# Eight attention heads: two small weight copies move from GpSimd to a DMA and to ScalarE

### What is the reference?

```python
def gat_layer(x, graph, W, b):
    h = x @ W
    s = jnp.einsum('bnd,bmd->bnm', h, h) * graph
    s = jnp.where(s == 0.0, NEG_INF, s)
    a = jax.nn.softmax(s, axis=2)
    return jnp.einsum('bnm,bmd->bnd', a, h) + b
heads = jax.vmap(lambda W, b: gat_layer(flow_x, graph, W, b))(Wh, bh)
...
x = jax.nn.leaky_relu(cat, negative_slope=0.01)
out = gat_layer(x, graph, W_out, b_out)
```

### What does the change do?

The copy to `w_now` becomes a DMA on the queue of SyncE, issued ahead of the two spreads of the pass; its semaphore now rises by 16 for each pass. The copy to `m_now` becomes an ACT Copy behind `v_part`, which has by then waited for the product with the old factor. GpSimd keeps the addition to `proj` and the leaky additions.

```diff
                 def head_out(pe, slot, p, use, half):
-                    pe.wait_ge(w_ok, p + 1)
+                    pe.wait_ge(w_ok, 16 * p + 1)
...
                 @block.sync
                 def _(sp):
                     sp.wait_ge(att.start_ok, 5)
-                    with sp.Fori(0, PASSES // 2) as i:
-                        for s in range(2):
-                            p = 2 * i + s
-                            for half in range(2):
-                                spread(sp, s, half, 2 * p + half + 1, 2 * p + half + 1, p + 1)
+                    sp.wait_ge(w_ok, 1)
+                    with sp.Fori(0, B) as b:
+                        for i, turning in pairs(sp):
+                            for s in range(2):
+                                p = H * b + 2 * i + s
+                                at = base(b, i, s, turning)
+                                wait_apart(sp, misc_used, at + 1)
+                                sp.dma_start(w_now[:, s], w_heads[:, (2 * i + s) % H, :]).then_inc(w_ok, 16)
+                                for half in range(2):
+                                    spread(sp, s, half, 2 * p + half + 1, 2 * p + half + 1, p + 1)
                     for half in range(2):
                         sp.wait_ge(rows_ok[half], 16 * PASSES + 1)
+                    sp.wait_ge(w_ok, 16 * PASSES + 1)
...
                                     if q == 0:
                                         v_part(a, at + V, 1 - s)
+                                        nc.scalar.activation(m_now[:], m_pair[:, (2 * i + s + 2) % H], ACT.Copy)\
+                                            .then_inc(m_ok, 1)
...
                                 wait_apart(pool, misc_used, at + 1)
-                                nc.gpsimd.tensor_copy(w_now[:, s], w_heads[:, (2 * i + s) % H, :]).then_inc(w_ok, 1)
                                 slot = (H * b + 2 * i + s + H - 2) // H
                                 nc.gpsimd.tensor_tensor(proj[:, slot, :], proj[:, slot, :], part[:], ALU.add)\
                                     .then_inc(proj_ok, 1)
-                                wait_apart(pool, misc_ok, at + V + 1)
-                                nc.gpsimd.tensor_copy(m_now[:], m_pair[:, (2 * i + s + 2) % H]).then_inc(m_ok, 1)
                                 leaky(pool, at + late(CAT[0], turning), 0)
```

More of the change, by code:

```diff
@@ L1450, in _ @@
                                 at = base(b, i, s, turning)
+                                slot = (H * b + 2 * i + s + H - 2) // H
                                 wait_apart(pool, misc_used, at + 1)
-                                nc.gpsimd.tensor_copy(w_now[:, s], w_heads[:, (2 * i + s) % H, :]).then_inc(w_ok, 1)
-                                slot = (H * b + 2 * i + s + H - 2) // H
                                 nc.gpsimd.tensor_tensor(proj[:, slot, :], proj[:, slot, :], part[:], ALU.add)\
                                     .then_inc(proj_ok, 1)
-                                wait_apart(pool, misc_ok, at + V + 1)
-                                nc.gpsimd.tensor_copy(m_now[:], m_pair[:, (2 * i + s + 2) % H]).then_inc(m_ok, 1)
                                 leaky(pool, at + late(CAT[0], turning), 0)
```

### What did one profiled run look like?

How to read it: one execution, slowest core, us unless ns; L and a number is a source line. 1 busy time by engine, 2 the same in 40 slices (tenths; PEclk the granted TensorE clock), 3 DMA queues, 4 the chain that set the end, 5 groups by cost and what they waited for, 6 DMA issues and landing times. The chain is left out here.

```text
span 2589.8 us, 46889 instructions
## 1 busy us (share of the span) xinstructions
PE 2380.8 (92%) x14471; PEld 1511.9 (58%) x14471; DVE 2210.5 (85%) x3335; ACT 1855.2 (72%) x3479; POOL 691.4 (27%) x674
## 2 busy tenths in 40 slices
PE   4989976999999999999999999999999997999399
PEld 3779965555555555555555555555555553555277
DVE  5337747999999999999999999999999996999622
ACT  4436643887887888888888788778888875888453
POOL 1027832222122222222221222312222232454300
PEclk9989987999999999999999999999999998999799
DMA  4022100010110111110110110011101101000001
GB/s 117 0 41 50 42 9 25 17 21 21 20 22 19 22 21 21 22 21 17 22 22 21 22 22 21 17 22 21 21 22 22 21 18 45 1 0 0 0 1 33
DMA packets 93741, 58.38 MB, mean 23 GB/s; under 512 B 73448, under 2 KB 74992, under 8 KB 93424
## 3 DMA queue, kind: packets, MB, share of 16 engines
q1 hardware_dynamic: 93552, 56.06, 10.1%
HBM read 44.24 MB, written 4.46 MB: 19 GB/s over the span
## 5 line engine op out<-in xcount | busy, mean ns | idle before, releaser
L1119 PEld LDWEIGHTS turnedh<-ident,scoreh 128*128 128x128 f32 x4096 | 455.3, 141 | 322.7 <-issue 204.3
L1162 ACT ACTIVATE scoreh<-scoreh,lowh 128x1024 f32<-128x1024 f32 x514 | 595.7, 1159 | 64.3 <-DVE lowh L1149 64.3
L1149 DVE CUSTOM_DVE_ANT_0 scoreh<-scoreh,zeroh 128x1024 f32<-128x1024 f32 x515 | 635.5, 1234 | 0.0
L1139 DVE TENSOR_TENSOR scoreh<-s_psh,adjs 128x1024 f32<-128x1024 f32 x516 | 624.6, 1211 | 11.3 <-PE s_psh L1109 11.3
L1172 ACT ACTIVATE prob_th<-turnedh 128x512 f32<-128x512 f32 x1024 | 555.7, 599 | 66.5 <-PE turnedh L1119 66.2
L1119 PE MATMUL turnedh<-ident,scoreh 128*128 128x128 f32 x4096 | 548.6, 277 | 7.2 <-issue 3.8
L1129 PE MATMUL o_psh<-prob_th,valuesh 128*64 128x512 f32 x2064 | 499.6, 605 | 2.1 <-DVE o_norm L1490 2.1
L1424 POOL TENSOR_TENSOR cat<-cat,positive 128x512 f32<-128x512 f32 x130 | 186.1, 1431 | 835.4 <-ACT positive L1366 835.4
L1144 DVE TENSOR_SCALAR zeroh<-scoreh 128x1024 f32<-128x1024 f32 x516 | 400.1, 775 | 0.0
L1109 PE MATMUL s_psh<-v_hh,xx_hh 64*128 64x512 f32 x1032 | 234.8, 451 | 4.3 <-DVE scoreh L1139 1.8
L1129 PEld LDWEIGHTS o_psh<-prob_th,valuesh 128*64 128x64 f32 x2064 | 125.5, 136 | 193.4 <-issue 192.1
(11 more groups left out here) (227 smaller groups left out, 3929.5 us busy)
## 6 DMA issues: line engine op xcount, KB each, us to landing
rinv_rows<-rinv_line SPq DMA_DIRECT2D x128, 256.0 KB, 4.0
node_a<-y SPq DMA_DIRECT2D x21, 256.0 KB, 3.5
adjs<-in_adj SPq DMA_DIRECT2D x8, 512.0 KB, 7.0
res<-in_x SPq DMA_DIRECT2D x8, 256.0 KB, 5.0
res_kept<-res SPq DMA_DIRECT2D x8, 256.0 KB, 2.0
rinv_line<-rinvh SPq DMA_DIRECT2D x128, 2.0 KB, 1.4
res_again<-res_kept SPq DMA_DIRECT2D x1, 2048.0 KB, 8.0
out<-res_again SPq DMA_DIRECT2D x8, 256.0 KB, 2.6
```

The source lines that it names most:

```text
L1119: ins = nc.tensor.transpose(self.turned[k][:, m * P:(m + 1) * P], self.score[:, j % 4, c:c + P], ident[:])
L1139: nc.vector.tensor_tensor(self.score[:, j % 4, :], self.s_ps[j % 2][:], adjs[:, j, :], ALU.mult)\
L1149: nc.vector.tensor_tensor_reduce(self.score[:, j % 4, :], self.score[:, j % 4, :], self.zero[:, j % 2, :], 1.0, 3.0e38, ALU.add, ALU.min, ...
L1162: nc.scalar.activation(self.score[:, j % 4, :], self.score[:, j % 4, :], ACT.Exp, scale=-1.0, bias=self.low[:, slot, j:j + 1], accum_out=s ...
```

### How fast was the old version?

| what | value |
|---|---|
| time, median of 3 runs | 2590.71 us (2590.36 to 2590.79) |
| the profiled execution's own time, and its span | 2591.62 us, 2589.8 us |
| busy share of the span: PE, DVE, ACT, POOL | 92%, 85%, 72%, 27% |
| `w_now` copy, POOL L1452 | 64 times, 50.8 us in all, 345/689/1182 ns shortest/median/longest |
| `m_now` copy, POOL L1457 | 64 times, 68.1 us in all, 387/1016/2101 ns |
| leaky additions, POOL L1424 | 130 times, 1431 ns each |
| addition to `proj`, POOL L1454, from 700 to 1800 us | 41 times, 1385 ns each |
| DVE idle before L1139, from 700 to 1800 us | 6.2 us (waiting for the scores of PE) |
| DVE idle before L1490, from 700 to 1800 us | 7.2 us |
| ScalarE copy of 128x512 to `v_h`, L1357 | 593 ns |

### Faster or slower?

Run time stayed within half a per cent, up by 0.29%.

The changed kernel took 2600.31 us, median of 7 runs (2597.51 to 2601.87), against 2590.79 us (2590.36 to 2593.96, 7 runs) for the kernel before: a ratio of 1.0029, 95% interval 1.0017 to 1.0040. It is slower by about 0.3%. Single executions of one kernel differ by up to 7.4 us here, and each profile is of one execution: 2591.62 us for the kernel before and 2597.51 us, the fastest of the seven, for the changed one. Sums over a profile are therefore compared with profiles, not with medians.

A forecast was written before the change was run, and what follows sets the result against it. VectorE was taken to set the pace in the passes; at most 21 us gained, about 13 us given back through the moved addition and ScalarE, so some 8 us less: 2583 us, range 2566 to 2598 us.

The forecast's parts named there:

- The moved addition takes back part of the gain: GpSimd's addition to `proj`, starting where the `w_now` copy did, runs over VectorE's scan; with ScalarE about 13 us given back.
- way to the other side: Moved addition meets the scan every pass, 0.38 us more against 0.19 us gained: 12 us more, 2603 us; slower: chance 0.21.
- VectorE sets the pace in the passes: From 700 to 1800 us VectorE is idle only about 14 us; removing GpSimd's 119 us of copies removes no wait.
- The copies' part in the delay: GpSimd's two copies hold up VectorE's scan by 0.33 us in the pass shown, 21 us if every pass were alike.
- ScalarE's copy mostly vanishes in a wait: New ScalarE copy costs some 0.4 us, 26 us over 64 passes, mostly lost in ScalarE's 0.98 us wait for VectorE.
- The DMA is off the path: The DMA that replaces the `w_now` copy is needed only a pass later, so it adds no time.

### Why was the prediction wrong?

The prediction said 2583 us, faster by 8 us; the kernel took 2600.31 us, slower by 9.5 us and outside the range of 2566 to 2598 us. The main cause of the slower time is that GpSimd's addition to `proj`, with the copy ahead of it gone, holds up VectorE's scan for zeros (`find_zeros`, a `tensor_scalar` that takes 0.68 us alone) by 1.09 us in each of the 16 turning passes, 17.4 us in all. A turning pass is one in which the next batch's inputs are turned as well, two of the eight of each batch. With that addition made to wait until the scan had ended, and nothing else of the changed kernel altered, the kernel took 2581.93 us (ratio 0.9962 to the kernel before, against 1.0029 without the wait).

- **The moved addition takes back part of the gain: the term that was mis-sized, and the step that failed.** The prediction let the addition run from 1224.90 for its mean of 1385 ns, so that the scan would be held up by 0.38 us more than by the copy (its own rows give 0.34 us), and put this together with ScalarE at 13 us. In the trace the addition was itself held up first. It began at 1224.66, under the mask (the VectorE instruction ahead of the scan) that ran from 1224.29 to 1225.49, and lasted 1.98 us, where it takes 1.28 us behind a scan. It ran its full 1.28 us just when the scan should have run. The price in a turning pass is thus nearly the whole addition, 1.09 us, where the copy cost 0.14 us: 0.95 us more, 16 times, 15.2 us. In the plain passes the addition holds up no scan. The prediction's way to the other side, 2603 us, came near the time by a wrong sum, which is luck: 0.38 us in all 64 passes in place of 0.95 us in 16.
- **VectorE sets the pace in the passes: right in the turning ones, wrong in the plain ones, and this failed too.** In a turning pass VectorE's records leave at most 0.08 us idle; 0.95 us more at one scan and 0.19 us less at another lengthened it by 0.77 us. In the second to fourth pass of a batch TensorE's records leave at most 0.02 us idle, and whether 0.19 us (ScalarE's copy alone), 0.27 us (the DMA alone) or 0.28 us (the whole change) was taken off VectorE, the pass went from 25.69 to 25.59 or 25.58 us. So the loss fell where VectorE sets the pace and most of the gain where it does not. Over all passes the scans and masks together took 1.0 us less of VectorE's time than before, and still the passes took 7.9 us more; the rest is VectorE waiting and the time behind `o_norm`.
- **The copies' part in the delay, 21 us if every pass were like the one shown: too large.** The pass shown was a turning one. The `w_now` copy held up a scan only in the 16 turning passes (2.2 us), the `m_now` copy held up 52 scans (10.0 us): 12.2 us. Not foreseen was that the mask is held up too, in plain passes: 48 times by 13.1 us in the kernel before and, by the leaky additions, 34 times by 6.3 us after. That gain was the larger one, and most of it did not reach the time.
- **ScalarE's copy mostly vanishes in a wait: right as far as the runs show.** With that copy alone the kernel took 2586.69 us (0.9982). It lasts 0.41 us, 26 us in all. In the turning passes the 0.19 us that the `m_now` copy had cost VectorE came through whole (28.67 to 28.48 us), so that there ScalarE's copy cost nothing. In the plain passes only 0.10 of 0.19 us came through, but ScalarE's copy is not what stopped the rest: with the DMA and without that copy 0.27 us was taken off VectorE, and these passes ended at the same 25.58 us.
- **The DMA is off the path: right.** With ScalarE's copy in place and GpSimd copying the weights, the kernel took 2586.69 us; with the weights in use brought by the DMA and GpSimd's copy going to a tile that nobody reads, 2586.93 us. What costs is not the DMA but the place that the gone copy left free: with the DMA but without ScalarE's copy the kernel took 2606.95 us (1.0056), for the same 16 scans were held up by 17.4 us.

The records fit one reading to 0.02 us: an instruction of one of the two engines waits for the other's to end, and whoever waits goes first when it ends. The mask (1224.29 to 1225.49) ends; the addition, waiting, runs 1.28 us from 1225.36 to 1226.64; the scan, issued at 1225.43, runs 0.68 us from 1226.51 to 1227.19, both 0.13 us before the recorded end of what they waited for. This is read out of the records; no run tests the order of the two by itself. In the kernel before, what waits under the mask is a copy whose shortest record is 0.345 us, and 1.28 - 0.345 = 0.94 us is the difference that was measured as 0.95 us. For the waiting itself the Trainium skill has the rule, on the page "SBUF — State Buffer", section "Who interferes with whom": VectorE and GpSimd share a pair of ports, which a `tensor_scalar` in a two-port mode, or an instruction with two inputs in SBUF beside a GpSimd instruction that reads SBUF, takes as an exclusive lock; "Whoever issues first gets the shared pair for the whole instruction; the other **fully blocks** (not throttle)." The trace agrees for the scan (0.68 us alone, 1.76 us here), and for the mask, which has two SBUF inputs (1.48 us behind an addition, 1.21 us otherwise). It also agrees for VectorE's multiplication, which has one input in PSUM: where the addition was made to wait for the scan, the multiplication ran beside it and kept its 1.21 us.

The multiplications' records are longer by 2.5 us in sum, but from start to next start they differ by 0.4 us, so this is no loss. The idle time before them is longer in every altered kernel (13.4 to 19.1 us for 11.3 us), with ScalarE's copy and without it. That fits TensorE setting the pace in the plain passes; no run shortened TensorE's work to show it directly.

### What carries over to other kernels?

Where two engines exclude one another, taking work off the idle one can cost time: what counts is not its busy time but which of its instructions stands in wait when the critical engine's instruction ends, and how long that one is by itself. Before removing a short instruction, ask what moves up into its place; a wait that puts the long one behind the critical engine's sensitive instruction cost nothing here and gained 0.67%. And read the collision and the pace in every kind of pass: the turning passes, a quarter of all, carried all of the loss, while the time freed in the plain passes mostly went into waiting for another engine. A mean over both kinds hid this. What was left untouched is larger: the leaky additions hold up 32 scans by 34.9 us, all in the turning passes, and no run made them wait.

### What did the runs show of the hardware that was not expected?

A GpSimd instruction can lose to VectorE and then make it pay: the addition took 1.28 us behind the scan, 1.72 us when issued under a scan, and 1.98 us when issued under a mask. In the last case it then held up the next VectorE instruction by 1.09 us, nearly its full length. In a plain pass of the kernel before the mask is the one that waits (timeline):

```profile
1169.29 1.28 POOL L1454 TENSOR_TENSOR proj<-proj,part 128x512 f32 x1
1170.17 1.48 DVE L1149 CUSTOM_DVE_ANT_0 scoreh<-scoreh,zeroh 128x1024 f32<-128x1024 f32 x1
...
1174.43 1.02 POOL L1457 CAST m_now<-m_pair 128x256 fp32r x1 [3.87 <-PE misch L1251]
...
1175.13 0.88 DVE L1144 TENSOR_SCALAR zeroh<-scoreh 128x1024 f32<-128x1024 f32 x1
```

Here too the waiting instruction ends as if it had begun 0.13 us before the recorded end of the other: 1170.57 - 0.13 + 1.21 = 1171.65, and 1175.45 - 0.13 + 0.68 = 1176.00, against recorded ends of 1171.65 and 1176.01.
